# Gate and up weights laid over 128 partitions, three quantisation jobs, and a new order of units

## The chip, the cores and the metric

The program runs on the 8 cores of one Trainium2 chip, each with its own share of the tokens; no core talks to another. The metric is the device time in microseconds of the slowest core, as the median of several runs.

## What is computed

One transformer block over 2,048 tokens of width 128: causal attention with 16 heads of width 8, and a feed-forward part of inner width 352 whose operands are rounded to a 4-bit grid in blocks of 16.

```python
def fp4_quant_dequant(x):          # blocks of 16 along the last dim
    scale = jnp.maximum(jnp.max(jnp.abs(xb), axis=-1, keepdims=True) / 6.0, 1e-12)
    idx = jnp.searchsorted(_MID, jnp.abs(xb / scale))
    return _GRID[idx] * jnp.sign(xb / scale) * scale
def fp4_linear(x, w):
    return jnp.einsum('bsk,nk->bsn', fp4_quant_dequant(x), fp4_quant_dequant(w))
def _L0_ffn_ref(x, w_gate, w_up, w_down):
    h = jax.nn.silu(fp4_linear(x, w_gate)) * fp4_linear(x, w_up)
    return fp4_linear(h, w_down)
x = x + attention(layernorm(x), Wq, Wkv, Wo)
x = x + _L0_ffn_ref(layernorm(x), w_gate, w_up, w_down)
```

## The kernel before

**Work of a core.** A core owns every eighth token, 256 queries in two segments of 128, and all keys up to them. Queries are grouped by 32; a group r needs 256 (r + 1) keys. Four heads (a quad) are done at once. Keys come in four chunks of 512, each loaded, normalised, transposed, projected, split into three bf16 parts, and spread over partitions by six DMAs into `KP`; the queries likewise into `QP` (block "q"). `POOL_SPREADS` (line 86) says which of these 30 spreads GpSimd's queue issues; SP issues the rest.

**Units and runs.** `RUNS` (line 77) lists (first group, last group, quad). A run is cut by segment into `UNITS`. For a unit, TensorE writes scores a bank of 512 keys at a time (line 1158; the diagonal is masked by line 1163), VectorE takes the maximum of each bank (line 1023) and then of the unit (line 1030), GpSimd splits the negated maximum into three parts (lines 895 to 901), and TensorE and ScalarE put them into `QP`. Only then may the run's probabilities be made: TensorE computes the transposed scores again with the maximum subtracted (line 1179), ScalarE takes the exponential (line 932), GpSimd zeroes what lies past the diagonal (line 851), and TensorE multiplies with the values (line 1206). One accumulator bank holds a run; ScalarE copies it out (`acc`, line 938), TensorE transposes it (line 1239) and VectorE divides by the denominator (lines 1070 to 1076).

**Feed-forward part.** When all four quads of a segment are done, TensorE transposes the attention (line 1243), projects it (line 1246), VectorE adds and normalises (lines 1084 to 1094), quantises the input, and so on: gate and up (line 1259), tanh (line 959), product (lines 1104 and 1107), quantisation of h, transposes (line 1266), the down product (line 1274), and the store (line 818).

**Quantisation.** A job is nine dependent steps (`quantise`, lines 755 to 791): block maximum (772), scale (774), reciprocal (776), scaling (779), exponent mask (782), rounding base (784), add (786), subtract (788), multiply back (790). `POOL_JOBS` (line 83) gives some steps to GpSimd, the rest are VectorE's. The gate and up weights lie in 8 tiles of 88 rows (`wgu_in`), in four jobs of 256 columns on 88 partitions; the down weights in two jobs of 176 columns on 128. The weights' jobs start behind the last unit's maximum (`WEIGHTS_BEHIND`). TensorE transposes the results (`w_T`, line 1280; `wd_T`, line 1286), and waits for all the jobs of that weight ahead of it.

**The order.** `make_orders` (line 433) is a planner: each step has a cost per engine (`stages`), needs (`needs`, line 268), and a rank; it fills each engine's list in the order of planned start, and the kernel then issues exactly that list, in order, with semaphore waits. `PATIENCE` and `RANK` (lines 374 and 376) steer the choice, and `BANK_SHARE` (line 210) limits how many PSUM banks scores and probabilities may hold. An engine that waits at one step of its list holds up all that follows in it.

## Time and profile before

| | us |
|---|---|
| median of 3 runs | 115.22 (115.08 to 115.5) |
| the profiled execution's own time | 114.28 |
| its span on the slowest core (7) | 112.5 |
| spans of the eight cores | 110.7 to 112.5 |
| VectorE busy | 95.1 |
| TensorE busy | 97.8 |
| GpSimd busy | 61.4 |
| ScalarE busy | 67.3 |

The span runs from the first to the last instruction of a core; the time lies about 1.8 us above it. PE is TensorE's matmuls, PEld its weight loads, DVE is VectorE, ACT ScalarE, POOL GpSimd, SP the sync engine's queue. PEclk is the clock granted to TensorE as a share of its upper level of 2.4 GHz; 0.5 is the lower level of 1.2 GHz. Matmuls overlap, so that TensorE's busy share is an upper bound of its work.

### The profile page before, as it was taken

Reading aid. Unit: us, or ns where it says so; the run is one execution under the profiler, and the core shown is the slowest. Engines: PE = TensorE matmul, PEld = TensorE weight load, DVE = VectorE, ACT = ScalarE, POOL = GpSimd, SP = SyncE. Lnnn points to the kernel's source line nnn. Section 1 sums busy time; section 2 is a strip of 40 time slices with the busy share of each in tenths; the row PEclk is TensorE's granted clock in tenths of the full one; section 3 lists DMA queues with packets and bytes.
Section 4 is the critical chain, followed back from the end, with each engine's and each line's share of the span. In section 5 each row is a group of like instructions: output and inputs, shape, how many; then the busy total and the mean of one; then the engine's idle time right before and its main releaser. Section 6 shows DMA issues by size and latency. Waiting matters only on the chain.

```text
span 112.5 us, 5387 instructions; the slowest of 8 cores (110.7 to 112.5 us)
## 1 busy us (share of the span) xinstructions
PE 97.8 (87%) x2262; PEld 78.0 (69%) x2262; DVE 95.1 (85%) x297; ACT 67.3 (60%) x154; POOL 61.4 (55%) x182
## 2 busy tenths in 40 slices
PE   2959899989996998999999899979809996939996
PEld 2948677648764686668767568858709785929995
DVE  4829999779999999999999999999991471998941
ACT  3970538655607892799877968999924653102220
POOL 7465999769955564435720434899940560206400
PEclk9999999999999999999999999999985599999999
DMA  2996076887530000000000000000000000000010
GB/s 54 177 301 179 7 229 200 259 249 210 163 99 0 6 9 0 6 6 0 6 6 0 6 0 6 9 9 0 6 3 0 6 6 0 6 0 0 0 29 23
DMA packets 4011, 6.39 MB, mean 57 GB/s; under 512 B 635, under 2 KB 2683, under 8 KB 3987
## 3 DMA queue, kind: packets, MB, share of 16 engines
q1 hardware_dynamic: 2835, 3.16, 9.8%
q0 software_dynamic: 864, 2.36, 7.0%
q10 hardware_dynamic: 288, 0.52, 2.5%
q8 instruction: 18, 0.29, 1.0%
q14 instruction: 6, 0.05, 0.2%
HBM read 1.98 MB, written 0.13 MB: 19 GB/s over the span
## 4 chain that ended last, share of the span: by engine, by line
DVE 60%; PE 19%; DMA 9%; POOL 8%; issue 3%; SPq 0%; ACT 0%; POOLq 0%
DVE part_max L1023 39%; DMA x_sb<-x_keys 6%; PE ps L1128 6%; POOL rstd L860 3%; PE ps L1206 3%; DVE q_a L779 3%; DMA KP<-parts 3%; DVE q_m L784 2%; DVE q_scale L772 2%; POOL QP L882 2%; PE ps L1259 2%; PE ps L1274 2%; DVE q_m L782 2%; PE ps L1179 2%; POOL KP L882 1%
## 5 line engine op out<-in xcount | busy, mean ns | idle before, releaser
L1023 DVE TENSOR_REDUCE part_max<-ps 128x1 f32<-128x512 f32 (+1 forms) x73 | 44.0, 673 | 0.6 <-PE ps L1163 0.6
L932 ACT ACTIVATE probs<-ps 128x512 f32<-128x512 f32 (+9 forms) x100 | 39.5, 468 | 6.1 <-PE ps L1206 2.9
L1179 PE MATMUL ps<-QP,KP 128*32 128x256 bf16 (+14 forms) x672 | 30.5, 259 | 0.1
L1158 PE MATMUL ps<-KP,QP 128*32 128x512 bf16 (+1 forms) x320 | 27.1, 359 | 0.6 <-DMA KP<-parts 0.5
L851 POOL TENSOR_SCALAR_AFFINE_SELECT probs<-probs 128x64 f32<-128x64 f32 (+1 forms) x76 | 18.4, 255 | 12.5 <-ACT probs L932 11.0
L1206 PE MATMUL ps<-probs,V 128*9 128x128 f32 (+14 forms) x672 | 25.1, 258 | 0.0
L1128 PE MATMUL ps<-ident_b 128*128 128x128 bf16 x310 | 21.4, 227 | 2.0 <-POOL ident_b L838 2.0
L1179 PEld LDWEIGHTS ps<-QP,KP 128*32 128x32 bf16 x672 | 18.2, 98 | 5.7 <-DVE part_max L1023 1.0
L1128 PEld LDWEIGHTS ps<-ident_b 128*128 128x128 bf16 x310 | 19.8, 103 | 2.9 <-POOL ident_b L838 2.0
L1206 PEld LDWEIGHTS ps<-probs,V 128*9 128x9 f32 x672 | 15.7, 93 | 3.1
L1158 PEld LDWEIGHTS ps<-KP,QP 128*32 128x32 bf16 x320 | 9.8, 95 | 3.5 <-issue 0.8
L1163 PE MATMUL ps<-strip_mask,ident_b 128*32 128x256 bf16 x128 | 8.6, 272 | 0.0
L882 POOL DMA_DIRECT2D KP<-parts x14 | 7.5, 538 | 1.0 <-ACT parts L946 1.0
L786 POOL TENSOR_TENSOR q_a<-q_a,q_m 88x256 f32<-88x256 f32 (+1 forms) x6 | 4.1, 691 | 5.1 <-DVE q_m L784 5.1
L895 POOL CAST neg_parts<-neg_max 128x4 bf16<-128x4 f32 (+1 forms) x9 | 2.1, 229 | 8.4 <-DVE neg_max L1030 8.4
L982 ACT CAST QP<-ps 3x512 bf16<-3x512 f32 (+1 forms) x9 | 4.8, 530 | 2.7 <-PE ps L1234 2.6
L905 POOL TENSOR_SCALAR f_var_eps<-f_mean_var 128x1 f32<-128x1 f32 x2 | 0.5, 227 | 9.5 <-DVE f_mean_var L1090 9.5
L1225 PE MATMUL ps<-xn_T,wa 128*128 128x512 f32 (+1 forms) x10 | 5.1, 594 | 0.2
L860 POOL TENSOR_TENSOR rstd<-var_eps,minus_half 128x4 f32<-128x4 f32 (+1 forms) x5 | 5.0, 1003 | 0.4
L1219 PE MATMUL ps<-ident,xn 128*128 128x128 f32 x18 | 3.6, 295 | 1.8 <-DVE xn L1051 1.8
L946 ACT CAST parts<-qk_rest 128x512 bf16<-128x512 f32 x5 | 3.1, 618 | 3.3 <-DVE qk_rest L719 1.4
L1219 PEld LDWEIGHTS ps<-ident,xn 128*128 128x128 f32 x18 | 2.3, 140 | 3.7 <-DVE xn L1051 2.3
(105 smaller groups left out, 148.9 us busy)
## 6 DMA issues: line engine op xcount, KB each, us to landing
KP<-parts POOLq DMA_DIRECT2D x14, 128.0 KB, 2.9
KP<-parts SPq DMA_DIRECT2D x10, 128.0 KB, 3.1
x_sb<-x_keys SPq DMA_DIRECT2D x3, 256.0 KB, 7.1
QP<-parts POOLq DMA_DIRECT2D x4, 128.0 KB, 2.6
wgu_in<-w_gate_up SPq DMA_DIRECT2D x1, 352.0 KB
...
```

The source lines that it names most:

```text
L851: nc.gpsimd.affine_select(out=newest, in_=newest, compare_op=ALU.is_ge, fill=0.0, base=CORES - 1, pattern=[[0, heads], [CORES, SUB]], chan ...
L860: nc.gpsimd.tensor_tensor(rstd[:, k, 0:t], var_eps[:, k, 0:t], minus_half[:, 0:t], ALU.pow).then_inc(rstd_done, 1)
L882: pool.dma_start(dst[r:MAX_ROW:PRODUCTS], parts[:, block_no(b), which[r]]).then_inc(qk_spread_2[b], 16)
L932: nc.scalar.activation(probs[:, i % P_RING, 0:n], ps[:, bank_of[step], 0:n], ACT.Exp).then_inc(prob_done, 1)
L1023: ins = nc.vector.tensor_reduce(maxima[:, slots[0]:slots[-1] + 1:slots[-1] - slots[0] or 1], pieces, AX_X, ALU.max)
L1128: pe.matmul(ps[:, ACC_BANK, OWN:OWN + P], ident_b[:], ident_b[:], start=True, stop=True, skip_group_check=True)
L1158: mm = pe.matmul(ps[GROUP * h:GROUP * (h + 1), slot, col:col + w], QP[:, 2 * g + k, head, GROUP * r:GROUP * (r + 1)], KP[:, 2 * g + k, k0: ...
L1163: mm = pe.matmul(ps[GROUP * h:GROUP * (h + 1), slot, col - STRIP:col], ident_b[:, 0:GROUP], strip_mask[:], start=False, stop=True, skip_gr ...
L1179: mm = pe.matmul(tile[c:c + GROUP, k * w:(k + 1) * w], KP[:, pair, kt * P + c:kt * P + c + GROUP], QP[:, pair, :, subs.start * SUB:subs.st ...
L1206: mm = pe.matmul(ps[rows:rows + DH + 1, ACC_BANK, end - n:end], V1[:, kt, g * QUAD + h, :], probs[:, i % P_RING, h % heads * n:(h % heads ...
L1219: mm = pe.transpose(bank[:, t * P:(t + 1) * P], xn[:, block_no(a[0]), t], ident[:])
L1225: mm = pe.matmul(bank[:, 0:w], wq if a[0] == "q" else wk, xn_T[:, n, 0:w], start=True, stop=True)
```

## The change

The gate and up weights are laid over all 128 partitions: five whole tiles of 128 rows, and the 64 rows left, cut in two halves of columns that sit above each other. They become two quantisation jobs of 352 columns, the down weights one of 352; GpSimd keeps only the last step of the former. The last step of segment 0's input quantisation goes to VectorE. The transposes of the weights become five of 128 by 128 and two small matmuls, and the planner counts the jobs' results as 1.5 us later than their planned end (`W_SLACK`). The runs begin with two of two groups each (two half-segment units), and the other runs are cut accordingly. GpSimd issues 10 spreads instead of 18. Some costs, patiences and ranks of the planner are new, and probabilities may hold one bank in the plan instead of two.

```diff
--- before.py
+++ after.py
@@ -65,26 +65,26 @@
 EXPONENT = 0x7F800000
 ROUND_BASE = 1.5 * 2.0 ** 22
 TIE_DOWN = 1.0 - 2.0 ** -22
-W_ROWS = 88
-W_TILES = 2 * INNER // W_ROWS
-W_JOBS = W_TILES // 2
+W_TILES = 2 * INNER // P
+W_LEFT = 2 * INNER - W_TILES * P
+W_JOBS = 2
 Q_STEPS = 9
+W_SLACK = 1.5
 WARM_UP = 40
 WARM_STEP = 3
 DOWN_ROWS = HALF // 2
 DOWN_TILES = INNER // DOWN_ROWS
 
-RUNS = [(0, 2, 0), (0, 4, 3), (0, 4, 1), (0, 8, 2), (2, 8, 0), (4, 8, 1), (4, 8, 3)]
+RUNS = [(0, 2, 3), (0, 2, 2), (0, 4, 1), (0, 4, 0), (2, 8, 2), (2, 8, 3), (4, 8, 0), (4, 8, 1)]
 UNITS = [(max(lo, s * GROUPS), min(hi, (s + 1) * GROUPS), g) for lo, hi, g in RUNS for s in range(SEGS)
          if lo < (s + 1) * GROUPS and hi > s * GROUPS]
 SETUPS = ("q", *range(CHUNKS))
 SPLIT_ON_VEC = ("q", 0, 1, 2)
 WEIGHTS_BEHIND = len(UNITS) - 1
-POOL_JOBS = {"w": (6, 7, 8), "wd": (), "x": (8,), "h": (6, 7, 8)}
+POOL_JOBS = {"w": (8,), "wd": (), "x": (), "h": (6, 7, 8)}
 
 ACT_LOADS = (1,)
-POOL_SPREADS = (("q", 0), ("q", 1), ("q", 4), ("q", 5), (0, 0), (0, 3), (0, 4), (0, 5), (1, 0), (1, 3), (1, 5), (2, 1),
-        (2, 2), (2, 3), (2, 5), (3, 0), (3, 1), (3, 2))
+POOL_SPREADS = (("q", 3), ("q", 5), (0, 2), (0, 3), (0, 5), (1, 1), (1, 2), (2, 2), (3, 0), (3, 1))
 
 
 def block_no(b):
@@ -165,7 +165,7 @@
 ENGINES = ("pe", "act", "vec", "pool", "sp", "dma")
 START = {"pe": 6.6, "act": 1.0, "vec": 4.3, "pool": 2.7, "sp": 0.7, "dma": 0.9}
 ISSUE_EACH = 0.006
-FETCHED, ASKED_AT, FETCH_US = 256, 130, 2.5
+FETCHED, ASKED_AT, FETCH_US = 256, 130, 2.3
 SWITCH_US = 0.11
 STAY_US = 0
 LATENCY = 0.2
@@ -174,16 +174,15 @@
 CHUNK_LATENCY = {"q": 2.4, 0: 4.0, 1: 3.0, 2: 3.0, 3: 3.0}
 DMA_LATENCY = 1.3
 DMA_US = 0.6
-POOL_DMA_US = 0.8
+POOL_DMA_US = 0.62
 ISSUE_US = 0.42
 SPREAD_US = 0.55
 LOAD_US = {"q": 0.6, "w": 1.2, "wf": 2.4}
 CHUNK_LOAD_US = 1.25
 QUANT_US = {"x": (0.18, 0.15, 0.15, 0.18, 0.16, 0.16, 0.18, 0.18, 0.18),
             "h": (0.29, 0.15, 0.16, 0.30, 0.21, 0.21, 0.29, 0.29, 0.29),
-            "wd": (0.29, 0.15, 0.16, 0.30, 0.21, 0.21, 0.29, 0.29, 0.29),
-            "w": (0.37, 0.14, 0.19, 0.38, 0.25, 0.25, 0.37, 0.37, 0.37)}
-JOBS = [("w", r) for r in range(W_JOBS)] + [("wd", r) for r in range(2)]
+            "w": (0.47, 0.16, 0.2, 0.48, 0.31, 0.31, 0.47, 0.47, 0.47)}
+JOBS = [("w", r) for r in range(W_JOBS)] + [("wd",)]
 JOBS += [(name, m, half) for name in "xh" for m in range(SEGS) for half in range(2)]
 
 STAGES = {
@@ -207,7 +206,7 @@
 
 IN_ORDER = {"f_stats", "f_rstd", "f_norm", "load", "counts", "ln_stats", "ln_rstd", "ln_norm", "proj", "rest_1", "part_2", "part_3", "max"}
 
-BANK_SHARE = {"score": 3, "prob": 2}
+BANK_SHARE = {"score": 3, "prob": 1}
 
 
 def spreads(b, queue=None):
@@ -227,18 +226,18 @@
     if kind == "score":
         u, j = a
         bank = score_banks(u)[j]
-        return ("pe", 0.215 + 0.107 * sum(diag for *_, diag, _ in bank)), ("vec", 0.62)
+        return ("pe", 0.215 + 0.107 * sum(diag for *_, diag, _ in bank)), ("vec", 0.6)
     if kind == "pv":
         return ("pe", QUAD * max(prob_width(*a) / 2400, 4 * ISSUE_EACH)),
     if kind == "prob":
         run, kt, _ = a
         heads, n = heads_at_once(run, kt), prob_width(run, kt)
         on_pe = ("pe", heads * max(n / 2400, 4 * ISSUE_EACH))
-        return (on_pe, ("act", 0.08 + heads * n / 1200)) + ((("pool", 0.25),) if on_diagonal(run, kt) else ())
+        return (on_pe, ("act", 0.06 + heads * n / 1200)) + ((("pool", 0.25),) if on_diagonal(run, kt) else ())
     if kind == "quant":
         job, i = a
         by = quant_engine(job, i)
-        return (by, QUANT_US[job[0]][i] * (1 if by == "vec" else 1.9)),
+        return (by, QUANT_US[job[0][0]][i] * (1 if by == "vec" else 1.9)),
     if kind == "load":
         return ("act" if a[0] in ACT_LOADS else "sp", ISSUE_US), ("dma", LOAD_US.get(a[0], CHUNK_LOAD_US))
     if kind == "spread":
@@ -323,8 +322,9 @@
         return after("load_wf", extra=LOAD_LATENCY) + after("max", WEIGHTS_BEHIND, by="vec")
     if eng == "pe" and kind in ("f_T", "h_T", "w_T", "wd_T"):
         jobs = {"f_T": [("x", *a, half) for half in range(2)], "h_T": [("h", *a)],
-                "w_T": [("w", r) for r in range(W_JOBS)], "wd_T": [("wd", r) for r in range(2)]}[kind]
-        return [need for job in jobs for need in after("quant", job, Q_STEPS - 1)]
+                "w_T": [("w", r) for r in range(W_JOBS)], "wd_T": [("wd",)]}[kind]
+        slack = W_SLACK if kind in ("w_T", "wd_T") else 0.0
+        return [need for job in jobs for need in after("quant", job, Q_STEPS - 1, extra=slack)]
     if kind == "gate_up" and eng == "pe":
         return after("f_T", a[0]) + after("w_T", 0) + after("w_T", 1)
     if kind == "down_0":
@@ -371,10 +371,10 @@
 URGENT = -100.0
 URGENT_PATIENCE = 0
 
-PATIENCE = {"pe": 0.21, "act": 0.24, "vec": 0, "pool": 0, "sp": 0.48, "dma": 0.27}
-
-RANK = {"score": -1.89, "max": -15.35, "ffn": 119.59, "weights": 32.7, "setup": (-24.19, -23.66, -9.68, -14.61, -1.34),
-        "proj_v": 98.07, "pv_lag": -26.41}
+PATIENCE = {"pe": 0.27, "act": 0.05, "vec": 0, "pool": 3.0, "sp": 0, "dma": 1.38}
+
+RANK = {"score": 37.03, "max": -74.32, "ffn": 160.68, "weights": -1.44, "setup": (-28.54, -20.12, -5.47, -10.71, 10.58),
+        "proj_v": 177.37, "pv_lag": -112.58}
 
 
 def first_unit(run):
@@ -575,7 +575,7 @@
         x_q = sb("x_q", [P, SEGS, D], F32)
 
         wa = sb("wa", [P, 4 * D + 1], F32)
-        wgu_in = sb("wgu_in", [W_ROWS, W_TILES, D], F32)
+        wgu_in = sb("wgu_in", [P, 2 * INNER], F32)
         wd_in = sb("wd_in", [P, INNER], F32)
         wgu_T = sb("wgu_T", [P, 2 * INNER], F32)
         wd_T = sb("wd_T", [DOWN_ROWS, DOWN_TILES, P], F32)
@@ -613,9 +613,9 @@
         f_var_eps = sb("f_var_eps", [P, SEGS], F32)
         f_rstd = sb("f_rstd", [P, SEGS], F32)
         fx = sb("fx", [P, SEGS, D], F32)
-        q_a = sb("q_a", [P, len(JOBS), 2 * D], F32)
-        q_m = sb("q_m", [P, len(JOBS), 2 * D], F32)
-        q_scale = sb("q_scale", [P, len(JOBS), 3, 2 * D // BLOCK], F32)
+        q_a = sb("q_a", [P, len(JOBS), INNER], F32)
+        q_m = sb("q_m", [P, len(JOBS), INNER], F32)
+        q_scale = sb("q_scale", [P, len(JOBS), 3, INNER // BLOCK], F32)
         fxq_T = sb("fxq_T", [P, SEGS, P], F32)
         th = sb("th", [P, SEGS, INNER], F32)
         hg = sb("hg", [P, SEGS, INNER], F32)
@@ -688,17 +688,17 @@
 
         def quant_views(job):
             if job[0] == "w":
-                data, rows = wgu_in[:, 2 * job[1]:2 * job[1] + 2].rearrange("p r k -> p (r k)"), W_ROWS
+                data = wgu_in[:, job[1] * INNER:(job[1] + 1) * INNER]
             elif job[0] == "wd":
-                data, rows = wd_in[:, job[1] * HALF:(job[1] + 1) * HALF], P
+                data = wd_in[:]
             elif job[0] == "x":
                 half = D // 2
-                data, rows = fx[:, job[1], job[2] * half:(job[2] + 1) * half], P
+                data = fx[:, job[1], job[2] * half:(job[2] + 1) * half]
             else:
-                data, rows = hg[:, job[1], job[2] * HALF:(job[2] + 1) * HALF], P
+                data = hg[:, job[1], job[2] * HALF:(job[2] + 1) * HALF]
             n, k = data.shape[-1], JOBS.index(job)
-            small = [q_scale[0:rows, k, j, 0:n // BLOCK] for j in range(3)]
-            return data, q_a[0:rows, k, 0:n], q_m[0:rows, k, 0:n], small, rows, n // BLOCK
+            small = [q_scale[:, k, j, 0:n // BLOCK] for j in range(3)]
+            return data, q_a[:, k, 0:n], q_m[:, k, 0:n], small, n // BLOCK
 
         def split_by(b):
             return "vec" if b in SPLIT_ON_VEC else "pool"
@@ -754,10 +754,10 @@
 
         def quantise(eng, unit, job, i):
 
-            data, a, m, (amax, scale, inv), rows, nb = quant_views(job)
+            data, a, m, (amax, scale, inv), nb = quant_views(job)
 
             def per_block(ap):
-                return ap.unsqueeze(2).broadcast_to([rows, nb, BLOCK])
+                return ap.unsqueeze(2).broadcast_to([P, nb, BLOCK])
 
             if i > 0:
                 wait_quant(eng, job, i - 1)
@@ -988,7 +988,8 @@
                     elif kind == "f_T":
                         last = nc.scalar.copy(fxq_T[:, a[0]], src[:, 0:P])
                     elif kind == "w_T":
-                        last = nc.scalar.copy(wgu_T[:, a[0] * INNER:(a[0] + 1) * INNER], src[:, 0:INNER])
+                        cols = slice(0, CHUNK) if a[0] == 0 else slice(CHUNK, 2 * INNER)
+                        last = nc.scalar.copy(wgu_T[:, cols], src[:, 0:cols.stop - cols.start])
                     else:
                         dst = hq_T[:, a[0], 2 * a[1]:2 * a[1] + 2] if kind == "h_T" else wd_T[:]
                         tiles = 2 if kind == "h_T" else DOWN_TILES
@@ -1273,15 +1274,19 @@
                         for j in range(2 * half, 2 * half + 2):
                             mm = pe.matmul(bank[:, 0:D], hq_T[:, m, j], wd_T[:, j], start=(j == 0), stop=(j == DOWN_TILES - 1))
                     elif kind == "w_T":
-                        half = W_TILES // 2
                         for r in range(W_JOBS):
                             wait_quant(pe, ("w", r))
-                        for r in range(half):
-                            mm = pe.transpose(bank[:, r * W_ROWS:(r + 1) * W_ROWS], wgu_in[:, a[0] * half + r],
-                                              ident[0:W_ROWS, 0:W_ROWS])
+                        for r in range(TILES * a[0], min(W_TILES, TILES * (a[0] + 1))):
+                            mm = pe.transpose(bank[:, r % TILES * P:(r % TILES + 1) * P], wgu_in[:, r * P:(r + 1) * P], ident[:])
+                        if a[0] == 1:
+
+                            k0, c0 = W_TILES * P, W_TILES % TILES * P
+                            for half in range(2):
+                                rows = slice(half * W_LEFT, (half + 1) * W_LEFT)
+                                mm = pe.matmul(ps[rows, b, c0:c0 + W_LEFT], wgu_in[rows, k0:k0 + W_LEFT], ident[rows, rows],
+                                               start=True, stop=True, skip_group_check=True)
                     else:
-                        for r in range(2):
-                            wait_quant(pe, ("wd", r))
+                        wait_quant(pe, ("wd",))
                         for j in range(DOWN_TILES):
                             mm = pe.transpose(ps[0:DOWN_ROWS, b, j * P:(j + 1) * P],
                                               wd_in[:, j * DOWN_ROWS:(j + 1) * DOWN_ROWS], ident[:])
@@ -1304,6 +1309,12 @@
     def by_partition(tiles):
 
         return np.ascontiguousarray(np.swapaxes(tiles, -3, -2))
+
+    def gate_up_by_partition(w):
+
+        whole = by_partition(w[:W_TILES * P].reshape(W_TILES, P, D)).reshape(P, W_TILES * D)
+        left = np.concatenate([w[W_TILES * P:, :W_LEFT], w[W_TILES * P:, W_LEFT:]])
+        return np.ascontiguousarray(np.concatenate([whole, left], axis=1))
 
     x = np.asarray(L0_attn_x).reshape(N, D)
     wkv = np.asarray(L0_attn_Wkv)
@@ -1316,7 +1327,7 @@
             "x_keys": by_partition(np.concatenate([np.repeat(x[0:1], copies, axis=0), x[:N - copies]]).reshape(CHUNKS, TILES, P, D)),
             "x_own": by_partition(x[core::CORES].reshape(SEGS, P, D)),
             "w_attn": np.concatenate([*w_attn, counts], axis=1),
-            "w_gate_up": by_partition(np.concatenate([np.asarray(L0_ffn_w_gate), np.asarray(L0_ffn_w_up)]).reshape(W_TILES, W_ROWS, D)),
+            "w_gate_up": gate_up_by_partition(np.concatenate([np.asarray(L0_ffn_w_gate), np.asarray(L0_ffn_w_up)])),
             "w_down": np.ascontiguousarray(L0_ffn_w_down),
         })
     nc = bacc.Bacc("TRN2", target_bir_lowering=False, num_devices=1)
```

## Rows read from the trace of the kernel before

**Rows 1.** The page of the slowest core: busy times, VectorE's forty slices, granted clock.
```profile
PE 97.8 (87%) x2262; PEld 78.0 (69%) x2262; DVE 95.1 (85%) x297; ACT 67.3 (60%) x154; POOL 61.4 (55%) x182
...
DVE  4829999779999999999999999999991471998941
...
PEclk9999999999999999999999999999985599999999
```

**Rows 2.** The chain of waits: start us, us, what, with count.
```profile
23.47 1.03 DVE part_max L1023 x2
...
61.63 7.79 DVE part_max L1023 x13
...
69.61 0.65 DVE q_scale L772 x2
...
74.70 0.08 DVE den L1070
...
76.48 0.20 DVE q_m L782
...
83.98 0.35 DVE wd_in L790
```

**Rows 3.** Timeline, TensorE, 66 to 93: start us, us, engine, line, operation.
```profile
80.66 0.33 PE L1243 MATMUL ps<-ident,attn 128*128 128x128 f32 x1
84.47 1.05 PE L1286 MATMUL ps<-ident,wd_in 128*88 128x128 f32 x4 [3.48 <-DVE wd_in L790]
...
85.53 1.38 PE L1280 MATMUL ps<-ident,wgu_in 88*128 88x88 f32 x8
...
91.20 1.39 PE L1206 MATMUL ps<-probs,V 128*9 128x128 f32 x72
```

**Rows 4.** Stretches of core 7: length; busy (instructions) PE, PEld, DVE, ACT, POOL; clock.
```profile
80.99:84.47 3.48, 0.00 (x1) 0.03 (x1) 3.30 (x8) 1.16 (x4) 1.76 (x3) 0.82 0.01 2
84.47:90.00 5.53, 5.53 (x75) 4.69 (x79) 1.96 (x10) 3.36 (x8) 1.52 (x5) 0.50 0.01 3
```

**Rows 5.** Core 0: span and clock; its longest wait; a stretch.
```profile
core 0: 111.5 us, clock 0.985
...
PE ps L1286 <- DVE wd_in L790: 3.1, 1, 3.1
...
84.00:90.00 6.00, 5.67 (x133) 4.98 (x133) 2.88 (x17) 4.09 (x10) 1.94 (x7) 0.72 0.01 3
```

**Rows 6.** The chain of waits, segment 1's input quantisation, two jobs of 64 columns.
```profile
98.18 0.35 DVE q_scale L772 x2
...
100.21 0.28 DVE fx L790 x2
```

**Rows 7.** Groups by form, VectorE: whole span, then 104.9 to 108.3 us.
```profile
L786 DVE TENSOR_TENSOR q_a<-q_a,q_m 128x64 f32<-128x64 f32 x4 | 0.7, 226 | 0.0
...
L786 DVE TENSOR_TENSOR q_a<-q_a,q_m 128x176 f32<-128x176 f32 x2 | 0.7, 332 | 0.0
...
L784 DVE TENSOR_SCALAR q_m<-q_m 128x176 f32<-128x176 f32 x2 | 0.5, 243 | 0.0
```

**Rows 8.** Groups by form, 69.5 to 84.4 us: VectorE, then GpSimd.
```profile
L784 DVE TENSOR_SCALAR q_m<-q_m 128x176 f32<-128x176 f32 x2 | 1.5, 726 | 0.0
...
L851 POOL TENSOR_SCALAR_AFFINE_SELECT probs<-probs 128x64 f32<-128x64 f32 x13 | 3.8, 323 | 0.1
```

**Rows 9.** Stretches from 33 to 69.6 us, summed.
```profile
sum 36.60, PE 34.74 PEld 24.68 DVE 36.29 ACT 28.50 POOL 16.35; mean PE 11.58 PEld 8.23 DVE 12.10 ACT 9.50 POOL 5.45
```

**Rows 10.** The start: timelines of SP and VectorE; the chain; a stretch.
```profile
13.78 1.31 SPq L814 DMA_DIRECT2D QP<-parts  x2
...
18.54 0.69 DVE L728 TENSOR_TENSOR parts<-qk_rest,parts 128x512 bf16<-128x512 f32 x1
...
19.63 3.04 DMA KP<-parts
...
20.00:24.00 4.00, 3.51 (x43) 2.54 (x46) 2.67 (x5) 3.08 (x6) 3.00 (x7) 1.00 0.83 247
```

## The prediction, made before the changed kernel was run

> **What bounds the kernel now.** I read the views from the coarse to the fine. The page of the slowest core comes first [rows 1]: VectorE is busy for 95.1 of 112.5 us, and its slices (counted from 0) are full from slice 9 to slice 29. TensorE's granted clock is full everywhere except in slices 29 to 31. Those are the two things to explain: VectorE sets the pace of the middle, and something in the last third slows TensorE.
>
> The chain of waits [rows 2] shows the middle. From the first score bank at 23.47 us the chain is VectorE's maxima: thirteen banks in 7.79 us, so 0.60 us a bank, again and again until the last unit's maximum ends at 69.6 us. Behind it come the weights' quantisation steps, from 69.61 to 74.70 and from 76.48 to 84.33; between them lie 1.78 us of softmax denominators.
>
> TensorE's timeline [rows 3] shows what that does. It ends a transpose of attention at 80.99 and then stands for 3.48 us on `wd_in`, the down weights' last quantisation step. The instructions queued behind that wait need no weights at all: the output projection of segment 0, and the last run's scores and products, the last of which end at 92.59. The stretches [rows 4] give the second half of the price: in the stall the clock falls, and from 84.47 to 90.00 it is 0.50, the lower of the two levels (1.2 GHz), with TensorE busy all through. Work that ran at 2.4 GHz would take half of those 5.53 us, so 2.77 us are lost to the clock. Core 7 pays 3.48 + 2.77 = 6.25 us. From 92.59 to the end, 19.9 us, there is a serial chain through the segments' feed-forward part.
>
> The other cores have the same wait. Core 0 [rows 5] stalls 3.1 us, and from 84 to 90 its clock is 0.72 on average, which loses 6 x 0.28 = 1.7 us: 4.8 in all, in a span of 111.5.
>
> **The change part by part.** *Quantisation jobs.* VectorE runs 4 x 6 + 2 x 9 = 42 steps for the weights now and would run 2 x 8 + 9 = 25; GpSimd runs 12 now and would run 2. A step on VectorE becomes wider (352 columns), so the question is what width costs. Undisturbed, two jobs of 64 columns took 18 steps from 98.18 to 100.49 [rows 6], 1.16 us a job. From 64 to 176 columns a two-operand step grows from 226 to 332 ns [rows 7], 0.95 ns a column, and seven of the nine steps have that width. A job of 352 is then at most 1.16 + 7 x 288 x 0.95 ns = 3.08 us, and without the last step, which stays on GpSimd for the gate and up weights, 3.08 - 0.40 = 2.68. The three jobs make 8.4 us against 5.09 + 7.85 = 12.94 now. Most of that gain is not work but disturbance: the same 176-column step (line 784) takes 726 ns beside GpSimd's steps and 243 ns without them [rows 7, 8]. The upper bound keeps GpSimd's remaining work in the way: thirteen masks of probabilities, 3.8 us [rows 8], would make it 12.2. I take 8.4, because the rows it comes from are undisturbed ones, and a mask is short.
>
> *Two half-segment units first.* The banks go from 73 to 74: two more of 256 columns, one fewer of 512. The first unit's pair took 1.03 us [rows 2], so a half bank is 0.43, and 2 x 0.43 - 0.60 = +0.26; a tenth unit maximum adds 0.19. VectorE's last maximum moves by +0.45 us. The runs cover the same triangle; four more small exponentials on ScalarE are covered by its idle time (it works 28.5 of 36.6 us from 33 to 69.6 [rows 9]) and cost nothing. Without that cover they would cost at most four times ScalarE's mean of 0.44 us (67.3 us over 154 instructions [rows 1]), 1.7 us.
>
> *Where the transposes stand.* TensorE reaches their place in today's order at 80.99, plus 0.45. VectorE would end the weights at 69.6 + 0.45 + 1.78 + 8.4 = 80.2, at the upper bound 84.0. So even without the slack of 1.5 us the wait has gone at the likely value; the slack only matters near the bound, because it lets the planner put the last run's products ahead. What is late next is the last run itself, which TensorE can then do at the upper clock. The transposes' own time changes little: twelve instructions become eleven, and the copies carry the same columns. I take 0 for it.
>
> *Spreads moved from GpSimd's queue to SP's.* Of the thirty spreads, GpSimd issues eighteen now and would issue ten, and SP takes eight more at 0.65 us of issue each [rows 10]. The first score waits for the spreads of chunk 0. The last of those parts is written by VectorE until 19.23, and the spread that released the score landed at 22.67, 3.04 us after its issue [rows 10]. Whichever queue issues it, it cannot land before about 22.3. Three SP issues standing in front of it would cost 2.0; a gain is limited to the 1.33 us that VectorE idles from 20 to 24 us. I take 0, as the part is late anyway, and keep -1.3 and +2.0.
>
> *The last step of segment 0's input quantisation* goes from GpSimd to VectorE: two steps of 0.14 us [rows 6]. It is free there, as VectorE works 1.96 of the 5.53 us behind the stall [rows 4]; at most +0.3. The *load* moves the same bytes on the same queue, and its use is 60 us later: 0.
>
> *Ranks and shares.* A probability may hold one bank instead of two, scores come behind probabilities in rank, weights ahead of denominators. The trace has no row for an order that does not exist yet. Bounds: nothing, as VectorE is fed without a gap today (36.29 of 36.60 us [rows 9]); or the rival below. I take 0.
>
> **The sum**, against the profiled execution (span 112.5 us, its own time 114.28, so 1.8 us lie around the span). Core 7: 112.5 - 6.25 + 0.45 = 106.7. Core 0: 111.5 - 4.8 + 0.45 = 107.2, which would be the slowest. The slowest core gives up 112.5 - 107.2 = 5.3 us, and the execution becomes 109.0. The median of the runs, 115.22, is 0.94 above the profiled one: 115.22 - 5.3 = **109.9 us**.
>
> **Rivals.** *(a) Part of the stall stays.* If GpSimd's masks still block VectorE, the weights end at 84.0 and TensorE, there at 81.4, waits 2.6 us. The clock may or may not fall in that; up to 2.8 us more. Taking half of that, the loss is 4.0 and the time 113.9. For it: line 784's 726 ns. Against it: the masks are short (0.32 us each) and the slack moves the transposes back. The Trainium skill, SBUF - State Buffer, section "Who interferes with whom", states that a VectorE operation with two SBUF inputs, or one in a two-port mode, and a GpSimd operation that reads SBUF exclude each other for a whole instruction, whichever comes first. By that rule the trace agrees (726 against 243 ns), and masks alone would be enough for this rival.
>
> *(b) The tail gets shorter too.* If the eleven transposes fall behind the last products, the 2.4 us from 84.47 to 86.91 (1.2 at the upper clock) leave the way to the last product; and segment 0's work on VectorE, which now sits in the 19.9 us, may come earlier. That gives 108.0 to 108.7. Against it: the chain of segment 1 has nothing to overlap with itself.
>
> *(c) Slower: the maxima starve.* This is decided between 33 and 69 us, on TensorE. It is busy for 34.7 of 36.6 us there [rows 9], though pipelined matmuls overstate that. With probabilities ranked ahead of scores, VectorE's reserve is three filled banks, 1.8 us. If the order puts more than that of probabilities and products between two banks, VectorE stands. The kernel becomes slower than before once the gaps add up to more than 5.3 + 0.6 = 5.9 us, 0.1 us for each of some 60 banks; at 0.11 it is 116.5. Against it: every probability passes through ScalarE, which idles 8.1 of these 36.6 us, so TensorE keeps up with both now.
>
> *(d) The change does not do what it says:* the transposes are placed where they were and the quantisation is no quicker, because the planner orders other steps into the space. Then 115.2 + 0.45 = 115.7, near no change.
>
> **How the numbers follow.** The forecast (108.7 to 111.2) has 0.56, (b) 0.14, (a) 0.16, (c) 0.10, (d) 0.04. A measurement of this kernel cannot tell less than about 0.5% (0.6 us) from no change. Faster are the forecast, (a) but for a part of 0.03, and (b): 0.83. Within 0.5%: (d) and that part, 0.07. Slower: (c), 0.10. The range leaves out (c) and (d), the worst of (a), and a tail of (b) below 107.0, about 0.2 together: 107.0 to 114.0. The unknown costs put the forecast at -1.3 - 1.2 below (the first score, the transposes) and +2.0 + 1.7 above (the spreads, the exponentials), which is inside or near these ends.
>
> **What would show it.** Right: no wait of TensorE on `wd_in` or `wgu_in` above 0.5 us, a clock of 1.0 from 80 to 92 us on every core, the last product at about 87 us instead of 92.59, line 784 at most 0.45 us for 352 columns, the weights done before 81 us, the last maximum at 70.1, and about 20 us from the last product to the end. Wrong: a last maximum after 72 us, which is (c); a clock of 0.5 in the last third, which is (a); or another wait of TensorE between 70 and 87 us, on an attention transpose or a bank, in the place of the one removed.

## The result and the profile after

The changed kernel takes 111.68 us (median of 4 runs, 111.43 to 112.75) against 115.15 for the kernel before; the ratio is 0.971, with an interval of 0.963 to 0.979. It is faster, and 1.8 us slower than the forecast of 109.9. The profiled execution took 111.48 us; its slowest core is core 6 with a span of 109.7.

The page of that core answers to [rows 1]: the busy times, VectorE's forty slices and the granted clock.

```profile
PE 97.3 (89%) x2315; PEld 76.3 (70%) x2315; DVE 91.2 (83%) x284; ACT 70.1 (64%) x160; POOL 50.9 (46%) x162
...
DVE  4838999698999999999999999999957706994941
...
PEclk9999999999999999999999999999999999999999
```

VectorE works 3.9 us less, and the dip of the clock in slices 29 to 31 has gone. The timeline of VectorE on core 6 answers to the chain of [rows 2] and to the steps of [rows 7, 8]:

```profile
70.18 0.17 DVE L1031 TENSOR_REDUCE neg_max<-part_max 128x4 f32<-128x16 f32 x1
...
73.06 0.59 DVE L784 TENSOR_SCALAR q_m<-q_m 128x352 f32<-128x352 f32 x2
...
79.07 0.34 DVE L784 TENSOR_SCALAR q_m<-q_m 128x352 f32<-128x352 f32 x1
...
80.57 0.53 DVE L790 TENSOR_TENSOR wd_in<-q_a,q_scale 128x352 f32<-128x352 f32 x1
```

The last maximum ends at 70.35 and the last weight at 81.10, 10.75 us later. Before, on core 7, it took 14.7 (69.61 to 84.33). A step of line 784 on 352 columns takes 0.34 us; 176 columns took 0.73 beside GpSimd. TensorE's timeline on the same core answers to [rows 3]:

```profile
79.90 0.77 PE L1280 MATMUL ps<-ident,wgu_in 128*128 128x128 f32 x5
80.60 0.33 PE L1286 MATMUL ps<-ident,wgu_in 64*64 64x64 f32 x4
...
86.99 0.64 PE L1291 MATMUL ps<-ident,wd_in 128*88 128x128 f32 x4
...
89.72 0.56 PE L1207 MATMUL ps<-probs,V 128*9 128x48 f32 x24
```

No transpose of a weight carries a wait in brackets any more, where one of 3.48 us stood. The last product ends at 90.28, though, not at 87.

**The tail shows something new.** Core 5, timeline of TensorE, then two stretches (length; busy time and instructions of PE, PEld, DVE, ACT, POOL; granted clock):

```profile
95.64 0.30 PE L1251 MATMUL ps<-ident,fx 128*128 128x128 f32 x1 [2.15 <-DVE fx L790]
96.39 2.59 PE L1260 MATMUL ps<-wgu_T,fxq_T 128*128 128x176 f32 x8
```
```profile
95.00:98.00 3.00, 2.36 (x16) 2.29 (x17) 0.98 (x7) 0.42 (x2) 2.10 (x5) 0.75 0.00 0
98.00:101.00 3.00, 3.00 (x29) 2.68 (x27) 2.62 (x11) 0.73 (x3) 0.88 (x2) 0.68 0.00 0
```

Core 7, the same two lines:

```profile
95.94 0.30 PE L1251 MATMUL ps<-ident,fx 128*128 128x128 f32 x1 [2.15 <-DVE fx L790]
96.69 1.43 PE L1260 MATMUL ps<-wgu_T,fxq_T 128*128 128x176 f32 x8
```

Both wait 2.15 us for segment 1's quantised input. On core 5 the clock falls behind the wait and eight gate and up products take 2.59 us instead of 1.43. Cores 2 and 4 do the same. Core 5 needs 21.3 us from its last product to its end, core 7 19.5.

### The profile page after: what moved, and what is told of

It reads as the page before. It is cut to its first block, busy times and chain, and to the rows that moved or that the text cites. A ratio compares the mean times of both kernels' runs of the same rounds, so it can differ in the third digit from the quotient of the medians.

```text
span 109.7 us, 5480 instructions; the slowest of 8 cores (107.5 to 109.7 us)
## 1 busy us (share of the span) xinstructions
PE 97.3 (89%) x2315; PEld 76.3 (70%) x2315; DVE 91.2 (83%) x284; ACT 70.1 (64%) x160; POOL 50.9 (46%) x162
## 4 chain that ended last, share of the span: by engine, by line
DVE 49%; PE 35%; DMA 7%; issue 3%; ACT 3%; POOL 1%; SPq 0%; ACTq 0%
DVE part_max L1024 37%; DMA x_sb<-x_keys 7%; PE ps L1129 6%; PE ps L1207 5%; PE ps L1180 5%; PE ps L1226 4%; PE ps L1230 3%; PE ps L1260 2%; PE ps L1275 2%; DVE stats L1042 2%; PE ps L1220 1%; PE ps L1159 1%; DVE neg_max L1031 1%; ACT probs L932 1%; DVE xn L1052 1%
## 5 line engine op out<-in xcount | busy, mean ns | idle before, releaser
L932 ACT ACTIVATE probs<-ps 128x384 f32<-128x384 f32 (+6 forms) x104 | 42.8, 453 | 8.6 <-PE ps L1180 6.2
L1024 DVE TENSOR_REDUCE part_max<-ps 128x1 f32<-128x512 f32 (+2 forms) x74 | 44.2, 669 | 0.4 <-PE ps L1159 0.4
L1180 PE MATMUL ps<-QP,KP 128*32 128x256 bf16 (+11 forms) x704 | 34.8, 249 | 1.0 <-issue 0.7
L1159 PE MATMUL ps<-KP,QP 128*32 128x512 bf16 (+1 forms) x320 | 28.6, 360 | 1.1 <-DVE part_max L1024 0.6
L1207 PE MATMUL ps<-probs,V 128*9 128x128 f32 (+11 forms) x704 | 27.9, 248 | 0.6 <-POOL probs L851 0.6
L1129 PE MATMUL ps<-ident_b 128*128 128x128 bf16 x298 | 20.7, 230 | 2.0 <-POOL ident_b L838 2.0
L1129 PEld LDWEIGHTS ps<-ident_b 128*128 128x128 bf16 x298 | 19.6, 104 | 2.7 <-POOL ident_b L838 2.0
L1235 PE MATMUL ps<-ident_b,neg_parts 128*3 128x128 bf16 x32 | 3.4, 218 | 2.0 <-DVE part_max L1024 1.7
L1230 PEld LDWEIGHTS ps<-wa,xn_T 128*128 128x128 f32 x32 | 4.2, 193 | 1.4 <-issue 1.4
L882 POOL DMA_DIRECT2D KP<-parts x8 | 4.5, 561 | 0.6 <-ACT parts L952 0.6
L1052 DVE TENSOR_SCALAR xn<-x_sb,mean_var,rstd 128x128 f32<-128x128 f32 x16 | 4.5, 351 | 0.1
```

The source lines that it names most:

```text
L932: nc.scalar.activation(probs[:, i % P_RING, 0:n], ps[:, bank_of[step], 0:n], ACT.Exp).then_inc(prob_done, 1)
L1024: ins = nc.vector.tensor_reduce(maxima[:, slots[0]:slots[-1] + 1:slots[-1] - slots[0] or 1], pieces, AX_X, ALU.max)
L1052: nc.vector.tensor_scalar(xn[:, n, t], tokens[:, t], mean_var[:, n, t, 0:1], rstd[:, n, t:t + 1], ALU.subtract, ALU.mult).then_inc(xn_done, 1)
L1129: pe.matmul(ps[:, ACC_BANK, OWN:OWN + P], ident_b[:], ident_b[:], start=True, stop=True, skip_group_check=True)
L1159: mm = pe.matmul(ps[GROUP * h:GROUP * (h + 1), slot, col:col + w], QP[:, 2 * g + k, head, GROUP * r:GROUP * (r + 1)], KP[:, 2 * g + k, k0: ...
L1180: mm = pe.matmul(tile[c:c + GROUP, k * w:(k + 1) * w], KP[:, pair, kt * P + c:kt * P + c + GROUP], QP[:, pair, :, subs.start * SUB:subs.st ...
```

## The experiments

The table gives medians over the eight cores of each profiled execution, read from the cores' timelines: when the last maximum ends, what lies from there to the last product, how many exponentials ScalarE does in that stretch, what lies from the last product to the end (the tail), and the ratio of the times to the kernel before with its interval. The stretches are good to about 0.05 us.

| kernel | last max | to last product | exps | tail | ratio |
|---|---|---|---|---|---|
| before | 68.97 | 22.38 | 36 | 19.84 | 1 |
| the change | 69.22 | 18.73 | 33 | 19.56 | 0.971 (0.963 to 0.979) |
| e1_slack0 | 69.57 | 18.89 | 33 | 20.99 | 0.975 (0.969 to 0.981) |
| e2_slack_only | 69.01 | 17.23 | 36 | 27.05 | 1.006 (1.002 to 1.010) |
| e3_jobs_only | 69.28 | 18.39 | 36 | 27.72 | 1.022 (1.013 to 1.030) |
| e7_pool_w | 69.37 | 19.66 | 33 | 20.43 | 0.981 (0.974 to 0.987) |
| e5_share2 | 69.70 | 17.12 | 34 | 27.68 | 1.026 (1.014 to 1.038) |
| e9_jobs_share1 | 69.58 | 21.93 | 40 | 20.80 | 1.001 (0.997 to 1.005) |
| e10_share1_only | 69.50 | 27.82 | 40 | 19.70 | 1.041 (1.032 to 1.050) |
| e6_warm | 69.40 | 18.54 | 33 | 21.05 | 0.979 (0.972 to 0.985) |
| e11_first | 71.42 | 19.05 | 32 | 20.50 | 0.985 (0.980 to 0.990) |
| e13_warm17 | 69.64 | 18.55 | 33 | 19.49 | 0.956 (0.951 to 0.960) |
| e14_runs_back | 70.53 | 20.34 | 37 | 20.47 | 0.987 (0.982 to 0.992) |
| e15_two_late | 70.52 | 17.66 | 32 | 19.60 | 0.959 (0.955 to 0.963) |

**Is the slack needed?** The first run takes it out.

```diff
-W_SLACK = 1.5
+W_SLACK = 0.0
```

> The changed kernel with the slack of 1.5 us taken out of the order, all else kept (ratio of the change to the kernel before: 0.971). TensorE then meets the gate and up weights' transposes two to three us of its own work earlier: behind the scores of the second-last run's key tile 10, which the changed kernel's slowest core did at 77.6 to 78.1 us, while VectorE ended the gate and up weights at about 79.9 and the down weights at 81.1. Theory A (the slack carries the gain; without it the quicker quantisation is not enough): TensorE waits 1.5 to 2.5 us on wgu_in there, the granted clock falls for a few us behind it, and the ratio comes back to 0.985 to 1.01. Theory B (the prediction's: the quicker quantisation alone removes the wait): the wait stays under 0.5 us, the clock stays 1.0 from 70 to 92 us, and the ratio is 0.967 to 0.977.

The prediction's theory B held. Core 0, timelines of TensorE and of GpSimd:

```profile
77.19 0.77 PE L1280 MATMUL ps<-ident,wgu_in 128*128 128x128 f32 x5
...
81.65 0.64 PE L1291 MATMUL ps<-ident,wd_in 128*88 128x128 f32 x4
```
```profile
74.62 1.74 POOL L790 TENSOR_TENSOR wgu_in<-q_a,q_scale 128x352 f32<-128x352 f32 x2 [3.20 <-DVE q_a L788]
```

GpSimd ends the gate and up weights at 76.36, before TensorE comes to them at 77.19. The expectation had put that end at 79.9. It had been done earlier in the changed kernel, too: on core 6, whose transposes stand at 79.90, GpSimd was done at 76.8. The intervals of 0.975 and 0.971 overlap: the slack is worth nothing that these times can tell. The traces do show a difference in the tail: on the four cores whose clock stays up it is 20.3 to 20.5 us, against 19.4 to 19.5 with the slack.

**The slack alone, and the jobs alone.** Both start from the kernel before.

```diff
-        return [need for job in jobs for need in after("quant", job, Q_STEPS - 1)]
+        slack = 1.5 if kind in ("w_T", "wd_T") else 0.0
+        return [need for job in jobs for need in after("quant", job, Q_STEPS - 1, extra=slack)]
```

> The kernel before with one part of the change, the 1.5 us of slack for the weights' transposes in the order; its layout of the weights, its six jobs and its runs are kept. The twelve transposes and the output projection of segment 0 then stand behind the last run's products. Theory A (the order carries the gain): no wait on the weights, clock 1.0 to the last product, which ends at about 86.3 us instead of 92.59 (less 6.25); the transposes (1.2 us) and segment 0's part, which no longer runs beside the products, lengthen the tail by 1 to 2.5 us, so the ratio is 0.955 to 0.975. Theory B (the quicker quantisation is needed): the weights end at 84.3 us as before and something waits for them in the tail, with a clock fall, and the ratio is 0.985 to 1.005.

The second takes the new layout, the three jobs and their `POOL_JOBS` row (`"w": (8,)`), with all else from before:

```diff
-POOL_JOBS = {"w": (6, 7, 8), "wd": (), "x": (8,), "h": (6, 7, 8)}
+POOL_JOBS = {"w": (8,), "wd": (), "x": (8,), "h": (6, 7, 8)}
```

> The kernel before with the other part: gate and up weights over 128 partitions, three jobs, only their last step on GpSimd; runs, ranks, spreads and the planner's prices stay as in the kernel before, with no slack. The transposes stand right behind the last product of the second-last run, the attention transpose of segment 0 behind them, which TensorE reached at about 80.9 us in the kernel before. The changed kernel's VectorE took 10.8 us from its last maximum to the last weight (70.27 to 81.10), so here the weights end at 69.5 + 10.8 = 80.3. Theory A (the quicker quantisation is enough in the order of before): a wait under 0.6 us, clock 1.0 from 80 to 92 us, the last product at 86 to 87 us, and a ratio of 0.945 to 0.965, better than the change's 0.971. Theory B (it needs the slack): a wait of 1 to 3 us on wgu_in or wd_in, with a clock fall behind it, and 0.975 to 1.0.

In both the wait on the weights is gone, and neither is faster. No theory had that: theory B of the slack alone had a time near the measured one, but for a wait in the tail that did not come. Core 5 of the run with the jobs alone, TensorE, then VectorE:

```profile
81.12 0.77 PE L1281 MATMUL ps<-ident,wgu_in 128*128 128x128 f32 x5
...
82.27 0.61 PE L1292 MATMUL ps<-ident,wd_in 128*88 128x128 f32 x4
...
86.63 1.42 PE L1208 MATMUL ps<-probs,V 128*9 128x128 f32 x72 [0.99 <-issue]
87.98 0.49 PE L1248 MATMUL ps<-wa,attn_T 128*128 128x128 f32 x2
```
```profile
88.50 0.29 DVE L1086 TENSOR_TENSOR x<-ps,x_q 128x128 f32<-128x128 f32 x1 [5.45 <-PE ps L1248]
```

The last product ends at 88.05, 4 us earlier after the last maximum than before. But segment 0's output projection (line 1248) now stands behind all products, where it stood ahead of the last run's; VectorE idles 5.45 us for it. What follows that projection, segment 0's normalising and quantising, had lain beside the products and falls into the tail: 27.7 us instead of 19.8. The 4 us gained are given back twice over.

**What was the stall worth?** Core 7 from its last maximum to its last product, before and with the jobs alone:

```profile
69.61:92.59 22.98, 18.78 (x629) 15.96 (x609) 18.37 (x76) 17.09 (x43) 16.00 (x41) 0.85 0.02 5
```
```profile
69.34:87.77 18.43, 16.01 (x627) 14.12 (x609) 11.30 (x39) 16.03 (x43) 8.27 (x27) 1.00 0.02 5
```

The stretch is 4.55 us shorter, where the prediction took 6.25 for the stall and its clock. TensorE's work is what the prediction made it: 18.78 - 2.77 = 16.01 us. Its idle time outside the stall has grown, from 22.98 - 18.78 - 3.48 = 0.72 us to 2.42, and 1.77 of this are two gaps called "issue" (0.51 us ahead of 77.95, 1.26 ahead of 86.35). All eight cores have 1.4 to 2.2 us of such gaps in this stretch. Each of the two on core 7 ends 2.4 to 2.6 us after a 16 KB transfer on the instruction queue (q8) began, at 75.32 and 83.96. That TensorE waits for instructions there is a reading of these rows; no run tests it.

**Which number keeps segment 0 beside the products?** The bank share, which the prediction had costed at nothing. The order's rule stays with narrow matmuls (scores, probabilities, products) while one is ready; with two banks for probabilities one nearly always is. That is read from the rule; and the share does not decide alone, as the kernel before has two banks and a tail of 19.8 us. Three runs: the change with two banks, the jobs with one bank, and one bank alone.

```diff
-BANK_SHARE = {"score": 3, "prob": 1}
+BANK_SHARE = {"score": 3, "prob": 2}
```

> The changed kernel with one number set back: a probability may again hold two banks instead of one. The order is planned anew, and in it the output projection and the feed-forward part of segment 0 stand behind the last run's products, as they did in the runs with the slack alone and with the jobs alone (there 27.3 and 28.4 us lay between the last product and the end, against 19.4 to 21.3 in the changed kernel). Theory A (the share decides the tail, because one bank less for probabilities leaves a bank for segment 0's projection): 26 to 29 us from the last product to the end, ratio 1.02 to 1.05, slower than the kernel before. Theory B (the share only sets how far probabilities run ahead): the last product comes 1 to 2 us earlier, the tail stays at 19 to 21 us, and the ratio is 0.955 to 0.970.

> The run with the jobs alone (1.0215, tail 28.4 us) with one more number of the change: a probability may hold one bank instead of two. Runs, ranks, patience, spreads, planner prices and slack stay as in the kernel before. The output projection of segment 0 then stands right behind the products of the second-last run again. Theory A (jobs and share carry the whole gain; runs, ranks, spreads and slack are worth nothing): no wait on the weights over 0.6 us, the last product at 87.5 to 89.5 us, a tail of 19 to 21.5 us, and a ratio of 0.960 to 0.980. Theory B (the runs and ranks are needed as well): the transposes, which stand after key tile 3 of the second-last run, come too early, TensorE waits 1 to 3 us for them and the clock falls, or the tail stays above 24 us; ratio 0.985 to 1.02.

> The kernel before with that one number alone (a probability may hold one bank instead of two), old layout and six jobs. The transposes then stand after key tiles 9 and 13 of the second-last run, the down weights' first. Theory A (the quicker quantisation is needed too): VectorE ends the weights at 84 to 85 us as before, TensorE reaches the down weights' transposes before 82 and waits 2 us or more, with the clock fall behind it; ratio 0.985 to 1.01. Theory B (the share alone makes the order in which the wait vanishes): no wait over 0.6 us and a ratio of 0.965 to 0.98.

With two banks the change becomes slower than the kernel before, as theory A had it: the tail is 27.7 us. But theory B was right on the other half: the products come 1.6 us quicker. Stretches from the last maximum to the last product on core 1; first the change, then the change with two banks, then the jobs with one bank:

```profile
69.89:88.84 18.95, 17.54 (x595) 14.06 (x588) 14.30 (x62) 16.69 (x41) 9.21 (x26) 1.00 0.02 4
```
```profile
69.84:86.93 17.09, 16.22 (x603) 13.89 (x596) 11.08 (x39) 15.52 (x40) 8.70 (x26) 1.00 0.02 5
```
```profile
69.95:91.87 21.92, 20.27 (x674) 15.06 (x666) 13.79 (x57) 18.55 (x47) 10.34 (x34) 1.00 0.02 4
```

The third fits neither theory in whole: no wait on weights, a tail back at 20.8, and still no gain, since its products end 3.2 us later than the change's. In the last run ScalarE is then without a gap (the same core's timeline):

```profile
85.24 5.64 ACT L933 ACTIVATE probs<-ps 128x512 f32<-128x512 f32 x13 [0.33 <-PE ps L1181]
```

Thirteen exponentials in 5.64 us are 0.43 each, and 40 of them are left after the last maximum, against 33 in the change. One bank lets probabilities fall behind during the scores unless something else brings them forward. One bank with the six old jobs is the worst kernel of all, core 1:

```profile
85.02 1.05 PE L1286 MATMUL ps<-ident,wd_in 128*88 128x128 f32 x4 [2.44 <-DVE wd_in L790]
```
```profile
85.00:97.00 12.00, 11.29 (x304) 8.86 (x304) 3.67 (x23) 8.87 (x20) 3.10 (x11) 0.76 0.02 5
```

The wait is back (theory A), and the clock is 0.76 for twelve microseconds behind it; the price, a ratio of 1.041, is above theory A's 0.985 to 1.01. With this order the quicker quantisation is needed: the three jobs bring the stretch to the last product from 27.8 to 21.9 us.

**What brings the probabilities forward?** The change with the runs of before:

```diff
-RUNS = [(0, 2, 3), (0, 2, 2), (0, 4, 1), (0, 4, 0), (2, 8, 2), (2, 8, 3), (4, 8, 0), (4, 8, 1)]
+RUNS = [(0, 2, 0), (0, 4, 3), (0, 4, 1), (0, 8, 2), (2, 8, 0), (4, 8, 1), (4, 8, 3)]
```

> The changed kernel with the list of runs of the kernel before (no half-segment units first, 73 banks instead of 74, nine unit maxima instead of ten); ranks, share, jobs, slack and spreads stay changed, and the order keeps segment 0's part beside the last run's products. Theory A (the two half units cost what the sum said, +0.45 us on the last maximum, and bring nothing): the last maximum comes 0.3 to 0.6 us earlier than in the changed kernel, the phase to the last product stays at 18.8 to 20.0 us, and the ratio is 0.962 to 0.972. Theory B (the runs are what lets probabilities run ahead during the scores, which is why the run with the old runs, the jobs and one bank ended 3.3 us later than the change): 37 or more exponentials are left behind the last maximum instead of 33, the last product comes 1.5 to 3 us later, and the ratio is 0.982 to 1.00.

Theory B, by the exponentials: 37 are left, and the last product comes 1.6 us later after the last maximum. That maximum itself is 1.3 us later, not earlier; 1.1 of this is denominators that the new order lets VectorE do from 66.06 to 67.2 (core 1), ahead of the last banks, so what the new list of runs costs the maxima by itself is not shown. Core 1 of this run and of the change, each over the same 45 us of the scores:

```profile
22.75:68.00 45.25, 42.12 (x1134) 28.11 (x1135) 44.41 (x90) 32.14 (x78) 21.05 (x86) 1.00 0.17 43
```
```profile
22.75:68.00 45.25, 42.74 (x1250) 29.89 (x1242) 44.59 (x86) 34.94 (x88) 21.72 (x90) 1.00 0.17 46
```

VectorE is equally busy; ScalarE does 34.94 us of work in the change and 32.14 here. With the new list of runs, ScalarE has done 2.8 us more by then. The list also cuts the other runs anew, and the half units were not tried apart from that.

This run (0.987) and the jobs with one bank (1.001) share the old list of runs. Between them lie the ranks, the patience, the spreads, the slack, the planner's prices and segment 0's last quantisation step; which of these brings the 1.4% was not tried, nor was the changed kernel with the six old jobs.

**Does GpSimd's disturbance matter?** GpSimd gets two more steps of each gate and up job, so that it has three again, as before.

```diff
-POOL_JOBS = {"w": (8,), "wd": (), "x": (), "h": (6, 7, 8)}
+POOL_JOBS = {"w": (6, 7, 8), "wd": (), "x": (), "h": (6, 7, 8)}
```

> The changed kernel with three of the nine steps of each gate and up job back on GpSimd, as in the kernel before (the order is planned anew by the same rule). This puts GpSimd's two-operand steps beside VectorE's again. Theory A (disturbance by GpSimd made most of the long quantisation): VectorE's steps on 352 columns that ran 0.34 us alone (line 784) take 0.7 us or more beside GpSimd's, the weights end 2 to 4 us later than 81.1, and with the slack unable to cover it TensorE waits again; ratio 0.98 to 1.00. Theory B (the width and number of jobs made it): the weights end at 80 to 81.5 us as VectorE is relieved of four steps of 0.53 us, and the ratio stays at 0.967 to 0.977.

Core 0: VectorE, GpSimd and TensorE.

```profile
77.42 0.97 DVE L784 TENSOR_SCALAR q_m<-q_m 128x352 f32<-128x352 f32 x1
```
```profile
77.27 0.93 POOL L788 TENSOR_TENSOR q_a<-q_a,q_m 128x352 f32<-128x352 f32 x1
```
```profile
79.61 0.41 PE L1207 MATMUL ps<-probs,V 128*9 128x128 f32 x8 [0.83 <-POOL probs L851]
```

The step of 0.34 us takes 0.97, as theory A says, yet the weights end at 79.9 (median over the cores; 80.0 in the change), as theory B says: what VectorE loses it saves in steps. Masks of probabilities on GpSimd are late instead, and TensorE waits 0.83 us for one. The stretch to the last product is 0.9 us longer, and the tail is 20.3 to 20.5 us where the clock stays up (19.4 to 19.5 in the change); the ratio of 0.981 is in theory A's range, but its interval overlaps that of the change. The rule of the Trainium skill that the prediction named (SBUF - State Buffer, "Who interferes with whom") agrees with the 0.97 against 0.34. The masks alone, rival (a), did not bring back the stall: on core 6 of the change the last six (78.25 to 81.21) lie beside VectorE's last steps, among them the one of 0.34 us, and TensorE waits for no weight.

**What does the clock in the tail cost?** The first attempt lengthens all 26 warming steps, the second only the 17 ahead of the wait.

```diff
-                        idle(WARM_STEP)
+                        idle(5 if a[0] == "x" else WARM_STEP)
```

> The changed kernel with five instead of three warming matmuls in each warming step ahead of segment 1's input transposes: TensorE, which waited 2.11 to 2.15 us there on every core (51 warming matmuls took 3.01 us, so 34 more take 2.0), stays busy to the end of the wait. Theory A (the idle stretch is what lets the clock fall on cores 2, 4 and 5, where the eight gate and up matmuls took 2.50 to 2.59 us against 1.43 on the others): the wait falls below 0.4 us, every core has those eight matmuls at 1.43 to 1.50 us and a clock of 1.0, and the ratio improves by 0.003 to 0.012 against 0.971, as the slowest core of a run is often one of those. Theory B (the clock falls for another reason, or the warming delays the chain): some cores still have 2.3 us or more there, or the transposes come later than VectorE's last step, and the ratio is 0.970 to 0.980.

```diff
-                        idle(WARM_STEP)
+                        idle(5 if a[0] == "x" and a[1] < 17 else WARM_STEP)
```

> The changed kernel with five instead of three warming matmuls in only those 17 warming steps that stand between segment 1's output projection and its input transposes, so that nothing is added behind them. (With five in all 26 steps the clock was 1.0 on every core, but the steps behind the transposes grew from 1.00 to 1.84 us ahead of the second half, the last product to the end took 20.9 to 21.0 us on cores 4 and 6, and the ratio was 0.979.) Theory A (the clock fall on some cores costs the program time): every core has the eight gate and up matmuls at 1.40 to 1.50 us, 19.4 to 20.0 us from the last product to the end, and the ratio is 0.958 to 0.968. Theory B (the cores where the clock falls are not the ones that end last, or something else is given back): ratio 0.969 to 0.975, as the change itself.

The first keeps the clock at 1.0 everywhere and gives the gain back: a tail of 21.05 us. The warming behind the wait grows too (on core 5 its last six steps take 1.84 us instead of 1.17), and VectorE's last step ends 0.9 us later after the last product than in the second. Another 0.5 to 1.0 us lie behind that step; on every core one more 16 KB transfer on the instruction queue begins there (106.33 on core 5) that the second run does not have, and whether that is the cause was not tested. The second, core 5:

```profile
91.48 4.91 PE L1129 MATMUL ps<-ident_b 128*128 128x128 bf16 x85
96.64 0.30 PE L1251 MATMUL ps<-ident,fx 128*128 128x128 f32 x1 [0.25 <-DVE fx L790]
...
97.39 1.43 PE L1260 MATMUL ps<-wgu_T,fxq_T 128*128 128x176 f32 x8
```

The order of the work is the changed kernel's to the last step. The clock is 1.0 on every core in all six runs, where each run of the change has it below 1.0 on three to six cores; the tail is 19.5 to 19.6 us on every core, and the time is 110.48 us, ratio 0.956 (0.951 to 0.960), a little better than theory A's 0.958. The intervals do not overlap: the fallen clock cost 0.971 - 0.956 = 0.015 of 115.2 us, 1.7 us (1.2 by the two medians, 111.68 and 110.48), about what a struck core loses in its tail (21.0 to 21.3 us against 19.5). In the profiled execution of the change the slowest core, 6, is not one of the struck ones.

**Can the two good halves be had together?** Two banks, with segment 0's steps let in among the narrow ones; first throughout, then both only from the last score on. The second run has the warming too, as six matmuls instead of three in the 13 steps that stand ahead of the wait in its order.

```diff
+FIRST = {("w_T", 0), ("w_T", 1), ("wd_T",)}
+FIRST |= {("out_T", run) for run in range(len(RUNS) - 2)}
...
-                    choices = urgent or same or choices
+                    first = [c for c in choices if c[3] in FIRST and c[2] <= clock[eng]]
+                    choices = urgent or first or same or choices
```

(`FIRST` also holds segment 0's `attn_T`, `out_proj`, `f_T` and, in the first of the two, `gate_up`. The second adds `not scores_left and` to the condition, and keeps one bank while scores are left.)

> The changed kernel with two edits to the order, to take back what the one-bank share gave away: a probability may hold two banks again, and segment 0's steps (weights' transposes, the transposes and projection of attention, the feed-forward's transpose and gate and up products) may break in among scores and products as soon as they are ready. Theory A (the share of one bank is needed only to let segment 0's work in between; it costs time in the last run): the phase from the last maximum to the last product, 17.1 us with two banks and 19.0 with one (core 1), comes to 17.5 to 18.8 with gate and up of segment 0 inside it, and the tail, 19.4 to 21.3 us in the changed kernel, loses segment 0's quantisation and comes to 16 to 19 us; ratio 0.935 to 0.960, faster than the change's 0.971. Theory B (ScalarE's exponentials or the products bound the phase, so that whatever is put in between is paid in full, and the tail is segment 1's own chain): 19 to 20 us and 19 to 20 us, ratio 0.965 to 0.975.

> The changed kernel with the warming of the last run but one (six matmuls in the 13 warming steps ahead of segment 1's input transposes), and with two banks for probabilities and the breaking in of segment 0's steps from the last score on only, so that VectorE's maxima are not held up (in the run where both held from the start, the last maximum came at 71.9 us on core 1 instead of 69.9). Gate and up of segment 0 stay behind the last product. Theory A (two banks make the last run's products 1.9 us quicker, as 17.1 against 19.0 us, and the tail keeps its 19.4 to 20 us): the last maximum at 69 to 70.3 us, 17.2 to 18.3 us to the last product, ratio 0.935 to 0.953, faster than 0.956. Theory B (what breaks in takes TensorE's time from the products, so the phase stays at 18.5 to 19.5 us): ratio 0.953 to 0.970.

The first failed, outside both theories: VectorE's last maximum comes 2.2 us later, the products take 19.05 us with gate and up inside, and the tail does not shrink. VectorE still quantises segment 0's hidden values between segment 1's steps (on core 5 from 90.02 to 94.33), as in the change. The second has its quick products (17.66 us) and its tail (19.60), and loses as much as the products gain (0.9 us, both against the warming alone) to a later last maximum. VectorE on its core 1 shows why:

```profile
67.87 0.15 DVE L1079 TENSOR_SCALAR den<-ps 128x4 f32<-128x4 f32 x1
...
68.80 0.29 DVE L1085 TENSOR_TENSOR attn<-ps,rden 128x32 f32<-128x32 f32 x2
69.01 1.28 DVE L1032 TENSOR_REDUCE part_max<-ps 128x1 f32<-128x512 f32 x2
```

What was let in on TensorE has its denominators on VectorE, and those stand 1.1 us ahead of the last two banks. An order that holds them back there was not tried. The run lands at 0.959, no different from the warming alone. The warming of 17 steps is the best version found.

## Why the prediction was right, and where its size was off

- **The stall and its clock** went as the prediction put it, on every core: no wait on weights, clock 1.0 from 70 to 92 us. The run with the jobs alone shows that the quicker quantisation suffices against the wait, the run without slack that the slack is not needed. Both were steps of the prediction.
- **The quantisation** was put at 10.2 us from the last maximum (1.78 + 8.4) and took 10.8: weights at 80.0 in the median, against 80.2. Some of the 0.6 us is disturbance that is left: on core 6 a step on 22 elements (line 774) took 0.57 us beside GpSimd's last two, and two such steps took 0.34 without. That most of the gain would be the end of disturbance did not hold: with GpSimd's steps back the disturbance is back (0.97 us), and the weights end at 79.9 all the same.
- **The value of the stall, 6.25 us on core 7, was too big.** With the jobs alone it came to 4.55 us on the same core, as shown above. The 1.7 us between are idle time of TensorE outside the stall, nearly all called "issue": here the stall had covered other waits, and they come out when it goes. The order of the two kernels differs as well, so that this holds for these two orders.
- **"Ranks and shares: I take 0" was the step that failed.** The prediction set the quicker jobs into the order of before, with its tail of 19.9 us. That order does not outlast them: with the jobs alone the tail is 27.7 us. The rest of the change takes 8.2 us of the tail back, and adds 0.3 us ahead of the last product (18.73 for 18.39). One bank makes up -7 to -8 us in the tail, as it keeps segment 0 beside the products, and +1.6 us (new list of runs) to +3.5 us (old list) in the products, as it holds ScalarE back. Neither the loss of 8 us nor its return stands in the sum; that they cancel, and leave the time within 1.8 us of the forecast, is luck. The two half units were costed at +0.45 us; the change with the old list of runs is 1.6% slower, through what ScalarE has left and where the denominators fall. Jobs, slack and share each bring nothing or a loss when made alone.
- **The tail** was forecast at 19.9 and is 19.4 to 19.5 on five cores, 21.0 to 21.3 on the three where the clock falls. The forecast had no term for this; without the fall the time is 1.2 to 1.7 us shorter.
- **The sum** on the slowest core: 70.35 + 19.93 + 19.42 = 109.7, against 70.1 + 16.9 + 19.9 = 106.9. That is +0.25, +3.0 and -0.5: the stretch to the last product is the term that was mis-sized. In the median of the cores it is off by 1.8 (18.73 for 16.9); core 6 adds 1.2, 0.71 of it one gap called "issue" ahead of 86.40. Only cores 3 and 6 have such a gap there. On them the 16 KB transfer on the instruction queue ahead of it begins 13.1 and 13.7 us after the last maximum, on the other six 11.0 to 11.8; that it comes late is seen, that it makes the gap is likely and was not tested.
- **Rivals.** (a) fell: no wait on weights is left on any core. (b) did not happen: the tail is 0.4 us shorter than forecast where the clock stays up, not 1.2 to 1.9. (c) did not happen: the last maximum is at 69.2 in the median, and VectorE is busy for 44.59 of the 45.25 us shown above. (d) fell: the weights take 10.8 us instead of 14.7.
